# Fewer and shifted filler products on TensorE in an eight-core fused attention and expert kernel

## The diff under test

Only calls of `keep_warm` change. Ahead of the inputs there are 12 fillers for 9; between there and the last path 14 for 20, at partly other places; in the last path 9 for 13. In all 35 for 42.

```diff
--- before.py
+++ after.py
@@ -1594,7 +1594,7 @@
 
             def start_warm():
                 pe.wait_ge(s_idle, 1)
-                keep_warm(9, banks[5])
+                keep_warm(12, banks[5])
 
             def convolve():
                 pe.wait_ge(s_x_in, 16)
@@ -1983,14 +1983,12 @@
             start_warm()
             convolve()
             query_key()
-            keep_warm(1, banks[5])
             turn_tokens(0)
             tokens_down()
-            keep_warm(1, banks[5])
             make_z(0)
+            keep_warm(1, banks[6])
             turn_keys()
             make_v(0)
-            keep_warm(1, banks[6])
             scores(0)
             tok_values()
             tok_queries()
@@ -1998,10 +1996,10 @@
             turn(0)
             turn4(0)
             tok_scores(0)
-            keep_warm(1, banks[5])
             weigh(0)
             tok_turn(0)
             turn_tokens(1)
+            keep_warm(1, banks[5])
             tok_weigh(0)
             make_v(1)
             make_z(1)
@@ -2015,6 +2013,7 @@
             heads_of(0)
             tok_heads(0)
             turn(1)
+            keep_warm(1, banks[3])
             project(0)
             project(1)
             turn4(1)
@@ -2023,26 +2022,23 @@
             weigh(1)
             project_values()
             project(3)
-            keep_warm(2, banks[5])
             pass1(0, 0)
             pass1(0, 1)
             tok_turn(1)
-            keep_warm(1, banks[5])
             pass1(0, 2)
             tok_weigh(1)
             keep_warm(3, banks[5])
             turn_max(0)
-            keep_warm(1, banks[7])
             tail_scores(0)
             pass1(1, 0)
             pass1(1, 1)
             tail_turn(0)
             pass1(1, 2)
+            keep_warm(1, banks[5])
             tail_weigh(0)
             pass2(0, 0)
             pass2(0, 1)
             turn_max(1)
-            keep_warm(2, banks[5])
             pass1(2, 0)
             pass2(0, 2)
             pass2(0, 3)
@@ -2084,21 +2080,20 @@
             c_first(0)
             turn_out(4)
             c_second(0)
-            keep_warm(2, banks[7])
             c_turn1(1)
             keep_warm(1, banks[7])
             c_center2(0)
             c_first(1)
-            keep_warm(2, banks[7])
+            keep_warm(1, banks[7])
             c_second(1)
-            keep_warm(2, banks[7])
+            keep_warm(1, banks[7])
             c_center2(1)
             c_turn1(2)
             keep_warm(2, banks[7])
             c_first(2)
-            keep_warm(2, banks[7])
+            keep_warm(1, banks[7])
             c_second(2)
-            keep_warm(2, banks[7])
+            keep_warm(3, banks[7])
             c_center2(2)
```

## The program it belongs to

```python
h = gelu(einsum('bnk,kd->bnd', unfold(x), weight) + bias)      # 4 tokens per image
h = concatenate([h, txt], axis=1)                              # 132 tokens, width 64
h = h + attention(layernorm(h), Wq, Wk, Wv)
x = layernorm(h)
sx = einsum('bsh,ndh->bnsd', x, hl_w) + hl_b[None, :, None, :]
q = einsum('bnsd,neod->bneso', sx, wq)
k, v = einsum('bnsd,nod->bnso', sx, wk), einsum('bnsd,nod->bnso', sx, wv)
att = softmax(einsum('bnesd,bntd->bnest', q, k) * d ** 0.5 + causal)
qkv = einsum('bnest,bntd->bnesd', att, v)
gs = softmax(einsum('bnsf,nef->bnse', out, gate_w) + gate_b)   # out: qkv, experts side by side
mixed = einsum('bnsed,bnse->bnsd', qkv_by_expert, gs)
hn = layernorm(mixed + resid, ln_g, ln_b)
hx = relu(fx @ fc1_w.T + fc1_b) @ fc2_w.T + fc2_b              # fx: hn by head
fout = layernorm(hx + fx, fnorm_g, fnorm_b)
h = h + fout * softmax(fout @ fgate_w.T)                       # gate per head
```

## Where the time went without the edit

| what | value |
|---|---|
| measured time, median of 3 runs | 89.42 us (88.04 to 91.06) |
| time of the profiled execution | 88.76 us |
| its span, slowest core (core 7) | 86.9 us; all cores 83.5 to 86.9 us |
| mean granted clock of the cores | 0.950 to 0.987 |
| TensorE busy, core 7 | 75.7 us (87%), 581 products |
| of that filler products | 15.1 us, 42 products, mean 452 ns |
| VectorE, ScalarE, GpSimd busy | 53.1, 40.0, 40.6 us |
| chain that ended last | TensorE 43%, DMA 15%, GpSimd 13%, VectorE 8%, ScalarE 6% |

### Profiler output for the unedited kernel

One profiled execution on the slowest core, in us unless ns is written; L12 is line 12 of the kernel. 1 busy time (PEld: TensorE's weight loads), 2 busy tenths in 40 slices (PEclk: granted clock), 3 DMA queues, 4 the chain that ended last, 5 costly groups with the idle time before them and its releaser, 6 DMA issues.

```text
span 86.9 us, 1732 instructions; the slowest of 8 cores (83.5 to 86.9 us)
## 1 busy us (share of the span) xinstructions
PE 75.7 (87%) x581; PEld 44.6 (51%) x581; DVE 53.1 (61%) x171; ACT 40.0 (46%) x126; POOL 40.6 (47%) x86
## 2 busy tenths in 40 slices
PE   4937999989989999999899969999999999999200
PEld 1308855746755877764454437465765264353100
DVE  5872160312964075997675745837878969948961
ACT  2410176293346765525646739578248513122210
POOL 7604030059660379996699303200003563199750
PEclk9999999999999999999999999999999999999995
DMA  1956680000000015553555300000000000000020
GB/s 20 278 128 90 172 269 16 0 0 8 0 0 0 0 40 139 141 138 88 141 127 129 67 23 1 6 0 0 8 0 0 0 0 0 0 0 0 0 49 17
DMA packets 6650, 4.55 MB, mean 52 GB/s; under 512 B 1708, under 2 KB 6377, under 8 KB 6642
## 3 DMA queue, kind: packets, MB, share of 16 engines
q1 hardware_dynamic: 5490, 3.65, 16.9%
q0 software_dynamic: 864, 0.45, 2.3%
q10 hardware_dynamic: 288, 0.36, 1.8%
HBM read 2.11 MB, written 0.14 MB: 26 GB/s over the span
## 4 chain that ended last, share of the span: by engine, by line
PE 43%; DMA 15%; POOL 13%; DVE 8%; issue 8%; ACT 6%; SPq 4%; ACTq 0%; POOLq 0%
POOL rs L601 7%; DMA tokw_sb<-in_tokw 7%; DMA qstack<-parts 4%; SPq L529 4%; PE bank L1900 4%; DMA kstack<-parts 4%; PE bank L1608 4%; PE bank L1847 3%; PE bank L1841 3%; POOL kstack L679 3%; PE bank L1593 2%; PE bank L1870 2%; PE bank L1646 2%; PE bank L1845 2%; PE bank L1659 1%
## 5 line engine op out<-in xcount | busy, mean ns | idle before, releaser
L601 POOL TENSOR_TENSOR rs<-var,half_neg 128x8 f32<-128x8 f32 (+1 forms) x6 | 8.5, 1428 | 16.6 <-DVE var L1414 16.1
L1593 PE MATMUL bank<-idle 128*128 128x512 bf16 x42 | 15.1, 452 | 1.2 <-DVE idle L1127 1.2
L679 POOL DMA_DIRECT2D kstack<-parts x24 | 12.5, 527 | 2.9 <-ACT parts L921 2.8
L962 ACT ACTIVATE pT<-bank 128x512 f32<-128x512 f32 x15 | 8.6, 592 | 2.9 <-PE bank L1847 2.8
L1277 DVE TENSOR_REDUCE mx<-bank 128x4 f32<-128x512 f32 (+1 forms) x12 | 7.9, 688 | 1.7 <-PE bank L1822 1.6
L1593 PEld LDWEIGHTS bank<-idle 128*128 128x128 bf16 x42 | 3.9, 110 | 6.1 <-issue 3.9
L601 POOL TENSOR_TENSOR rstd<-var,half_neg 128x4 f32<-128x4 f32 x4 | 4.1, 1031 | 4.7 <-DVE var L1149 3.1
L1847 PE MATMUL bank<-qstack,kstack 99*128 99x512 bf16 (+1 forms) x16 | 6.1, 382 | 0.0
L1841 PE MATMUL bank<-masks_sb 128*128 128x512 bf16 x16 | 6.1, 380 | 0.0
L1818 PEld LDWEIGHTS bank<-kstack,qstack 96*128 96x128 bf16 x64 | 3.6, 97 | 3.4 <-issue 1.7
L1818 PE MATMUL bank<-kstack,qstack 96*128 96x64 bf16 (+1 forms) x64 | 4.6, 206 | 0.8 <-DMA kstack<-parts 0.8
(11 more groups left out here) (262 smaller groups left out, 179.9 us busy)
## 6 DMA issues: line engine op xcount, KB each, us to landing
qstack<-parts SPq DMA_DIRECT2D x24, 66.0 KB, 2.2
k<-in_c SPq DMA_DIRECT2D x1, 456.5 KB, 5.8
kstack<-parts POOLq DMA_DIRECT2D x24, 16.5 KB, 2.0
masks_f<-in_masks SPq DMA_DIRECT2D x1, 266.0 KB, 5.3
tokw_sb<-in_tokw ACTq DMA_DIRECT2D x1, 224.0 KB, 5.7
tokw_sb<-in_tokw SPq DMA_DIRECT2D x1, 224.0 KB, 5.3
kA<-in_ca SPq DMA_DIRECT2D x1, 152.0 KB, 3.0
xs<-in_x SPq DMA_DIRECT2D x1, 144.0 KB, 2.9
```

Of the source, the lines that this page charges most:

```text
L601: return pool.tensor_tensor(rs, var, half_neg[0:rows, 0:n], ALU.pow)
L679: pool.dma_start(kstack[b][in_stack(i)], parts[b][0:P:2, part, QH:PCOLS]).then_inc(keys_in[b], 16)
L962: act.activation(pT[b % 2][:, n, :], banks[2 + n % 2][:, :], ACT.Exp).then_inc(s_ex, 1)
L1593: pe.matmul(bank[:, :], idle[:, 0:P], idle[:], start=True, stop=True)
```

## Expected

TensorE's queue was taken to bound the kernel to about 31 us and from 67 to 76 us, query/key splitting, DMAs and passes between. 0.8 + 0.5 = 1.3 us off 89.42 gave 88.1 us, range 86.4 to 90.2.

## Measured

New time over old: 1.0265, so slower.

| what | before | after |
|---|---|---|
| measured time, median of 20 runs | 89.62 us (87.42 to 92.07) | 90.44 us (89.49 to 91.85) |
| ratio to before, 95% interval | | 1.0265 (1.0206 to 1.0324) |
| time of the profiled execution | 88.76 us | 89.49 us |
| its span, slowest core | 86.9 us (core 7) | 87.7 us (core 1) |
| mean granted clock of the cores | 0.950 to 0.987 | 0.875 to 0.954 |

The change made the kernel 2.65% slower, about 2.3 us. The ratio is taken over undisturbed runs only, so it can differ from the ratio of the two medians (0.8 us apart here), here and in the experiments.

The account below looks back on a forecast made before the run.

Parts of the forecast that it names:

- the rival: Fewer fillers lower the granted clock; two dips where TensorE sets the pace cost 3.4 us, about 91.5 us; chance 0.14.
- The term of 0.5 us for the last path: Last path: four fillers fewer in TensorE's queue save 0.8 to 1.2 us, 0.5 us after GpSimd's and VectorE's work.
- The term of 0.8 us for the stretch up to the last projection: Behind the inputs: three fillers off the chain save 1.4 us, two put in give back 0.6 us; net 0.8 us.
- the early dip of the clock: At the start: core 0's clock of 0.66 over five microseconds, up to 1.7 us lost; the longer start may remove it.

## Review

### Why the prediction was wrong

The prediction said 88.1 us, a gain of 1.3 us: 0.8 us from the fillers taken out between the inputs and the last projection, 0.5 us in the last path, where 9 fillers stand for 13. It came out 2.65% slower, interval 2.1 to 3.2%.

**The main cause: in the last path TensorE's granted clock falls from 2.4 to 1.2 GHz.** With four fillers less there it falls at 70 to 75 us on seven of eight cores (in the changed kernel, and with only the last path changed), and on none of them does it rise again before the last product. From the first group's `c_turn1` to the last `c_center2` a core takes 11.5 us before and 13.4 to 14.6 us after. With only the last path's fillers changed the kernel took 90.84 us against 88.58 (medians of 4 and 15 runs), about the whole size of the loss; with the changed kernel's last path put back to 13 fillers every core took 11.5 us there again and the ratio fell from 1.0265 to 1.0104.

**The failed step: the sum was worked as if the clock stayed as it was, and the fall stood only as the rival.** So the last path entered the sum as a gain of 0.5 us, where it lost 3 us. The prediction named the rival with its right kind, a lower granted clock with fewer fillers, and an end at 91.5 us. But it gave it 0.14, and it looked for two new short dips like the one of 5 us that a core had at the start. What came was one fall that didn't end before the kernel did, and on nearly all cores at once. The rival's 3.4 us, two dips at 1.7 us, are close to the 3 us by luck: they are the price of another event in another place.

**What a filler is worth there.** Before, TensorE stood in short products from 69 us on, with fillers where it would have waited. The pair between the first group's `c_second` and the second group's `c_turn1` covers an idle time that is 0.40 us without it (GpSimd's `yn` is what ends it). With that pair alone put back, six of eight cores were back at 11.62 to 11.64 us; one took 12.27 us, and one fell early and took 14.12. That this one pair missing is enough for the fall wasn't tried.

**The term of 0.5 us for the last path was zero even at full clock.** The prediction read 3.31 us of "issue" in the chain before, from 72.47 us on, as time in TensorE's queue. One core of the changed kernel kept its clock, and shows what four fillers less bring then: 11.62 us for 11.51, nothing. Its chain has the same gap, 3.30 us, and GpSimd waits as long as before. GpSimd's timeline on that core (core 6 after):

```profile
68.55 0.40 POOL L662 TENSOR_TENSOR yn<-y,rs 128x128 f32<-128x128 f32 x1
72.29 4.22 POOL L601 TENSOR_TENSOR rs<-var,half_neg 128x4 f32<-128x4 f32 x3 [3.34 <-DVE var L1414]
```

and on core 7 before:

```profile
72.07 0.40 POOL L662 TENSOR_TENSOR yn<-y,rs 128x128 f32<-128x128 f32 x1
75.82 4.21 POOL L601 TENSOR_TENSOR rs<-var,half_neg 128x4 f32<-128x4 f32 x3 [3.35 <-DVE var L1414]
```

Both wait for VectorE's variance of the third group, which came no sooner with fewer fillers. So the 3.31 us were GpSimd's wait and not TensorE's queue. Fillers in that stretch stood in waits of TensorE and cost nothing as long as the clock was full. At the low clock they are no longer free: each further one took 0.43 us (one 0.54 and three 1.39 us on the chain) for 0.22 at full clock (one 0.39 and three 0.82 us on the core that kept it), and 3.9 us of them lay on the chain of the slowest core. With no filler at all in the last path, and the rest as changed, the ratio was 1.0144, the median 89.06 us: less than with nine that don't hold the clock, and more than with thirteen that do (ratio 1.0104, whose interval overlaps, and 88.23 us, the rest as changed). Between the first `c_turn1` and the last `c_center2` the cores took 12.9 us in the median with none, 14.5 with nine and 11.5 with thirteen.

**The term of 0.8 us for the stretch up to the last projection came out in the mean, but by luck, and it didn't last.** The prediction took three fillers off the chain of the slowest core at 0.54, 0.54 and 0.32 us and put two in at 0.3. The two prices of 0.54 us are of the low clock: that core ran at it up to 16.3 us, where its clock row says full. On cores with the full clock throughout, the stretch from the first product with inputs to the first mask product of pass 1 took 27.0 us with the old fillers (5 cores) and 26.9 with those up to the last projection changed (6 cores): one filler less was worth 0.1 us. (It took 26.6 us where the pair ahead of pass 1 was gone too, 24 cores; for that the prediction counted nothing.) Still that mask product began at 34.6 us in the mean of the 24 cores profiled with the old start and at 33.8 in the 40 with the changed one. Much of this is the clock: with nine fillers ahead of the inputs, 8 of 24 cores rose to full only at 9.8 to 16.3 us and took 28.1 to 30.7 us for the stretch; with twelve, all 40 had risen by 7.2 us.

Behind that TensorE waits for `qtail`, made from a query stack that a DMA brings. Before, a core waits there 0.4 us in the mean; with the last path put back, 1.2. The product behind the wait began at 39.2 us in the mean with the old start and at 38.8 with the changed one, so half of the 0.8 us was gone. Then 20 of the 40 cores had the low clock for some microseconds between 36 and 48 us, and 3 of the 24, which cost 1.7 us each; 20 of these 23 had waited 1.3 us or more, as only 3 of the other 41 had. The last path began at 66.4 us in the mean for 66.1: the cores that were ahead came out behind. With the old last path and everything else changed the ratio was 1.0104 (1.0031 to 1.0177). What share of this the start and the passes have stays open: changed alone they gave 1.0106 (1.0014 to 1.0197) and 1.0021 (0.9909 to 1.0132). The medians over all runs were a little below before's in all three (88.23 for 88.58, 88.29 and 88.45 for 88.64), so this part of the loss, unlike that of the last path, is at the edge of what was measured.

**The start.** Twelve fillers for nine cost no time that can be told from the spread: the first product with inputs started at 6.7 us in the median for 6.6, though on 9 of 40 cores it now stood right behind the fillers, and on none of the 24 with nine. They were expected to take away the early dip of the clock, and didn't: a fall between 7 and 20 us came on 2 of 24 cores with nine and on 5 of 40 with twelve. What they took away is the late rise, which the prediction didn't know of.

The Trainium skill's page "TensorE: Matmul & The Clock Gate", section "What's actually happening", says that the low clock is the default and activity releases it. The trace agrees on two levels, 1.00 and 0.50, with other values only in windows in which the clock changes. On the release it differs, and the measurement decides: in the last path 0.50 stayed through windows that the record has as busy 2.00 of 2.00 us. The same page's section "HAM oscillation — how this bites in real kernels" describes waits for a DMA after which the next products start slow. The trace agrees in kind: 20 of 23 cores fell after a wait of 1.3 to 2.3 us for the query stack.

### What to carry to other kernels

A filler that stands in a wait is nearly free while the clock is full, and taking it out can cost the clock of all that follows: here nine fillers in the last path, too few to hold the clock, were worse than thirteen and worse than none. After each such step read the granted clock by windows on all cores, not the time of the fillers, and look at the start by how long like products take, since the clock row can say full there when it is not. Being earlier at a wait for a DMA is at best part of a gain; here half was lost in the wait, and the rest went with the clock falls behind it.

### What the runs showed of the hardware that was not expected

- Which core falls is not settled by the program: after the change seven cores fell in the last path and one, with the same instructions, didn't; with the last path alone changed it was again seven and one.
- A fall is long beside what holds it off: a pair of fillers in an idle time of 0.4 us, against 3 us lost.
- With nine fillers ahead of the inputs 8 of 24 cores reached the full clock only at 9.8 to 16.3 us; with twelve all 40 had by 7.2 us.
- Between two levels of the clock a pair of products (L1971, 65x256 in float32) took 0.65 and 1.11 us, one of L1979 0.45 and 0.71 us.
